# A new order of work on every engine in the first part of a vision-tower kernel

**Profile.** The page is one execution under the profiler, slowest core; times in us unless marked ns, Lnnn a source line. Parts: engine busy times, 40 slices in busy tenths (PEclk is TensorE's granted clock), DMA queues, the critical chain, the costliest instruction groups (busy, mean ns, idle before and its releaser), DMA issues.

```text
span 1465.4 us, 61995 instructions
## 1 busy us (share of the span) xinstructions
PE 1231.6 (84%) x24796; PEld 862.1 (59%) x24796; DVE 840.2 (57%) x3768; ACT 683.4 (47%) x1911; POOL 852.9 (58%) x1222
## 2 busy tenths in 40 slices
PE   3899889898989898988888886089988999889983
PEld 2777677676767676766777665045544444444441
DVE  2776776766756767677667775134444444444441
ACT  3444444434433444344344441057666666656661
POOL 1255555555554545555555555227777777777777
PEclk9988998989967989899799997589999999999997
DMA  3222222222211212222222211354444444444430
GB/s 68 49 52 54 52 51 56 50 51 54 52 48 43 59 47 55 54 54 53 51 53 53 52 44 26 119 148 125 127 123 117 128 116 130 121 124 124 124 97 1
DMA packets 100016, 110.09 MB, mean 75 GB/s; under 512 B 21952, under 2 KB 71783, under 8 KB 99728
## 3 DMA queue, kind: packets, MB, share of 16 engines
q1 hardware_dynamic: 79760, 88.45, 22.6%
q0 software_dynamic: 19968, 17.66, 4.6%
HBM read 67.48 MB, written 25.39 MB: 63 GB/s over the span
## 4 chain that ended last, share of the span: by engine, by line
PE 45%; issue 21%; POOL 15%; DVE 13%; SPq 3%; DMA 2%; ACT 1%; POOLq 0%; DVEq 0%
POOL out L532 15%; PE score_ps L1019 9%; PE score_ps L1115 4%; DVE probs L769 4%; PE front_ps L1071 4%; PE qkv_ps L1061 3%; PE qkv_ps L1055 3%; DVE sent L791 3%; PE front_ps L986 3%; PE qkv_ps L995 3%; PE score_ps L1029 2%; PE score_ps L1123 2%; PE score_ps L1104 2%; PE qkv_ps L999 2%; PE qkv_ps L1048 2%
## 5 line engine op out<-in xcount | busy, mean ns | idle before, releaser
L532 POOL DMA_INDIRECT out<-result,rows x368 | 371.0, 1008 | 162.7 <-issue 113.2
L505 POOL DMA_INDIRECT scratch<-sent,dest x256 | 258.7, 1011 | 73.1 <-issue 63.8
L490 POOL TENSOR_TENSOR rstd<-var,minus_half 128x4 f32<-128x4 f32 x64 | 66.5, 1040 | 311.4 <-DVE var L740 311.4
L664 ACT ACTIVATE hidden<-score_ps,weights 128x512 f32<-128x512 f32 x368 | 223.1, 688 | 50.8 <-PE score_ps L1180 50.8
L769 DVE TENSOR_TENSOR probs<-score_ps,decay_mask 128x512 f32<-128x512 f32 x256 | 159.1, 683 | 103.9 <-PE score_ps L1019 95.8
L595 ACT ACTIVATE heads_T<-score_ps 128x256 f32<-128x256 f32 x64 | 24.6, 384 | 361.7 <-PE score_ps L1115 361.7
L1180 PE MATMUL score_ps<-x_T,weights 64*128 64x256 f32 x1472 | 186.2, 393 | 0.0
L1192 PE MATMUL qkv_ps<-hidden,weights 128*64 128x512 f32 x736 | 178.2, 605 | 0.0
L1180 PEld LDWEIGHTS score_ps<-x_T,weights 64*128 64x128 f32 x1472 | 136.2, 189 | 29.1 <-issue 16.4
L924 DVE TENSOR_TENSOR scaled<-rows 128x256 f32<-128x256 f32 x92 | 39.1, 425 | 192.1 <-DMA rows<-scratch 192.1
L1115 PE MATMUL score_ps<-probs,v_pad 64*32 64x64 f32 x8192 | 128.9, 260 | 13.4 <-issue 12.2
(11 more groups left out here) (150 smaller groups left out, 2307.6 us busy)
## 6 DMA issues: line engine op xcount, KB each, us to landing
weights<-in_bucket_weights SPq DMA_DIRECT2D x92, 388.0 KB, 3.7
xin<-in_x SPq DMA_DIRECT2D x128, 128.0 KB, 2.8
qk_heads<-qk_T SPq DMA_DIRECT2D x256, 64.0 KB
rows<-scratch SPq DMA_DIRECT2D x92, 140.0 KB, 2.2
out<-result,rows POOLq DMA_INDIRECT x368
scratch<-sent,dest POOLq DMA_INDIRECT x256
scratch<-padding_sb SPq DMA_DIRECT2D x29, 140.0 KB, 2.1
padding_sb<-in_padding SPq DMA_DIRECT2D x1, 140.0 KB, 2.2
```

The source lines that it names most:

```text
L490: gp.tensor_tensor(rstd[two(u)][:, :], var[:, :], minus_half[:, :], ALU.pow).then_inc(rstd_done, 1)
L505: gp.indirect_dma_start(out=scratch[:, :], out_offset=bass.IndirectOffsetOnAxis(ap=dest[two(y)][:, b:b + 1], axis=0), in_=sent[y.slot][:, ...
L532: gp.indirect_dma_start(out=out.rearrange("b t c -> (b t) c"), out_offset=bass.IndirectOffsetOnAxis(ap=ids, axis=0), in_=result[two(k)][:, ...
L664: sc.activation(hidden[two(k)][n][:, :].rearrange("p (q i t) -> p i q t", q=2, i=2), up_ps[:, 2 * (n // 2):2 * (n // 2) + 2, 2 * P * (n % ...
```

**Old kernel.**

| what | value |
|---|---|
| median of 3 runs | 1466.1 us (1463.93 to 1468.17) |
| the profiled execution, its own time | 1467.16 us |
| its span in the profile | 1465.4 us |
| TensorE matmul (PE) busy | 1231.6 us, 84% of the span |
| TensorE weight load (PEld) busy | 862.1 us, 59% |
| VectorE (DVE) busy | 840.2 us, 57% |
| GpSimd (POOL) busy | 852.9 us, 58% |
| ScalarE (ACT) busy | 683.4 us, 47% |
| PE busy in the stretch 500 to 700 us (first part) | 175.39 of 200 us |
| granted TensorE clock in the same stretch | 0.92 of full speed |

**Task.**

```python
# h: (8, 4096, 64) float32
h = silu(x_flat) @ W_base.T + b_base + sigmoid(x_flat[..., None] * bases).flat @ W_spline.T + b_spline

q, k, v = split_heads(layernorm(h) @ w_qkv)          # 8 heads of 8 channels
for each chunk of 128 tokens:
    scores = (q_i @ k_i.T) * mask                    # mask: decay with distance, causal
    o_i    = scores @ v_i + (q_i * q_dec) @ S
    S      = blk * S + (k_i * k_dec).T @ v_i
h = h + o @ w_proj + b_proj

xf = layernorm(h)
top_w, top_i = top_k(xf @ Wg + bg, 2); top_w = softmax(top_w)
h = h + sum over the two experts e of top_w[e] * (gelu(xf @ W1[e] + b1[e]) @ W2[e] + b2[e])
```

**Patch.** The orders inside a step change on TensorE, VectorE, ScalarE and GpSimd. On TensorE the input projection goes ahead of `turn_h2`, the embedding's two halves go between the tiles of the scores, the gate goes behind the outer products, and the counting goes behind the carry. On VectorE the choice of experts and the placing move one stage later (from w to z and from z to y) and to other places in the step. `embed_T` and `member` get a second buffer. The gate's result moves from a bank of `score_ps` to the upper half of a bank of `qkv_ps`. Places where only an index `[two(u)]`, `[two(v)]` or `[two(z)]` is added are left out below.

```diff
-        embed_T = sb("embed_T", [P, 2 * CHUNK])
+        embed_T = [sb(f"embed_T{s}", [P, 2 * CHUNK]) for s in range(2)]
-        member = sb("member", [P, TILES, NB], BF16)
+        member = [sb(f"member{s}", [P, TILES, NB], BF16) for s in range(2)]
-        GATE, H = slice(0, TILES * (EXPERTS + 1)), slice(0, TILES * C)
+        GATE, H = slice(2 * CHUNK, 2 * CHUNK + TILES * (EXPERTS + 1)), slice(0, TILES * C)
...
@@ gpsimd, step
-                if z.exists:
-                    find_pair(z)
                 if u.exists:
                     deviation(u)
                 if z.exists:
                     number_tokens(z)
                 if y.exists:
                     send(y, (0, 1))
+                if z.exists:
+                    find_pair(z)
+                if y.exists:
+                    send(y, (2, 3))
                 if w.exists:
                     h2_deviation(w)
-                if y.exists:
-                    send(y, (2, 3))
                 if z.exists:
                     weigh_pair(z)
...
@@ scalar, copy_embed and step
-                if v.back(1).exists:
-                    act.wait_ge(kv_ready, v.back(1).count(1))
+                if v.back(2).exists:
+                    act.wait_ge(kv_ready, v.back(2).count(1))
...
                 if w.exists:
+                    square_h2(w)
+                if w.exists:
                     copy_h2(w)
-                    square_h2(w)
                 if u.exists:
                     copy_qkv(u)
+                if v.exists:
+                    copy_embed(v)
+                if f.exists:
+                    for n in range(3):
+                        features(f, n)
                 if z.exists:
                     gap_tanh(z)
-                if f.exists:
-                    features(f, 0)
-                if v.exists:
-                    copy_embed(v)
                 if a.exists:
                     copy_heads(a)
-                if f.exists:
-                    features(f, 1)
-                    features(f, 2)
...
@@ vector, own_heads, find_member and step
                     dve.wait_ge(mid_ready, u.count(1))
+                    if u.back(2).exists:
+                        dve.wait_ge(gate_ready, u.back(2).count(1))
...
-                if z.back(1).exists:
-                    dve.wait_ge(counted, z.back(1).count(1))
+                if z.back(2).exists:
+                    dve.wait_ge(counted, z.back(2).count(1))
...
                 if u.exists:
                     deviations(u)
-                if w.exists:
-                    gate_spread(w)
+                if y.exists:
+                    place(y)
                 if u.exists:
                     decay_qk(u)
                 if z.exists:
-                    find_member(z)
+                    gate_experts(z)
                 if a.exists:
                     for r in range(4):
                         mask_scores(a, r)
-                if w.exists:
-                    gate_experts(w)
                 if u.exists:
                     own_heads(u, 0)
+                if z.exists:
+                    find_member(z)
+                if w.exists:
+                    gate_spread(w, u)
+                if u.exists:
+                    own_heads(u, 1)
                 if a.exists:
                     add_attention(a)
-                if u.exists:
-                    own_heads(u, 1)
-                if z.exists:
-                    place(z)
...
@@ tensor, project_in, scores, gate, embedding and step
                 if u.back(1).exists:
                     pe.wait_ge(state_done, u.back(1).count(1))
+                if u.back(3).exists:
+                    pe.wait_ge(spread_step, u.back(3).count(SPREAD, 1))
...
-            def scores(a, w, u):
-                pe.wait_ge(heads_loaded[two(a)], a.nth(2, 4 * 16))
-                if a.back(1).exists:
-                    pe.wait_ge(heads_copied, a.back(1).count(1))
-                    pe.wait_ge(h2_done, a.back(1).count(1))
-                if w.exists:
-                    pe.wait_ge(spread_step, w.count(SPREAD, 1))
-                if u.exists:
-                    pe.wait_ge(h_copied, u.count(1))
-                for b in range(TILES):
+            def scores(a, u, b):
+                if b == 0:
+                    pe.wait_ge(heads_loaded[two(a)], a.nth(2, 4 * 16))
+                    if a.back(1).exists:
+                        pe.wait_ge(heads_copied, a.back(1).count(1))
+                        pe.wait_ge(h2_done, a.back(1).count(1))
+                    if u.exists:
+                        pe.wait_ge(h_copied, u.count(1))
...
                 for q in range(2):
-                    at = 2 * (EXPERTS + 1) * q
-                    last = te.matmul(score_ps[:, 2, at:at + 2 * (EXPERTS + 1)], h2_T[:, CHUNK * q:CHUNK * (q + 1)],
+                    at = GATE.start + 2 * (EXPERTS + 1) * q
+                    last = te.matmul(qkv_ps[:, 0, at:at + 2 * (EXPERTS + 1)], h2_T[:, CHUNK * q:CHUNK * (q + 1)],
...
-            def embedding(v, w):
-                pe.wait_ge(feat_done, v.count(3))
-                if w.exists:
-                    pe.wait_ge(h2_copied, w.count(1))
-                for n in range(2):
-                    for j in range(2):
+            def embedding(v, n):
+                if n == 0:
+                    pe.wait_ge(feat_done, v.count(3))
+                    if v.back(3).exists:
+                        pe.wait_ge(h2_copied, v.back(3).count(1))
+                for j in range(2):
...
                 if u.exists:
                     turn_h(u)
-                if w.exists:
-                    turn_h2(w, u)
-                if y.exists:
-                    count_group(y)
                 if u.exists:
                     project_in(u)
                 if w.exists:
-                    gate(w)
-                if v.exists:
-                    embedding(v, w)
+                    turn_h2(w, u)
+                for n in range(2):
+                    if a.exists:
+                        scores(a, u, 2 * n)
+                        if n == 0:
+                            scores(a, u, 1)
+                    if v.exists:
+                        embedding(v, n)
                 if a.exists:
-                    scores(a, w, u)
+                    scores(a, u, 3)
                 if u.exists:
                     outer(u)
-                if z.exists:
-                    rank(z)
+                if w.exists:
+                    gate(w)
                 if a.exists:
                     heads(a)
                 if u.exists:
                     carry(u)
+                if y.exists:
+                    count_group(y)
+                if z.exists:
+                    rank(z)
                 if a.exists:
                     project(a)
```

More of the change, by code:

```diff
@@ L561, in copy_embed @@
                 act.wait_ge(embed_ready, v.count(1))
-                if v.back(1).exists:
-                    act.wait_ge(kv_ready, v.back(1).count(1))
-                sc.activation(embed_T[:, :], front_ps[:, 0, EMBED], ACT.Identity, bias=embed_bias[:, 0:1])\
+                if v.back(2).exists:
+                    act.wait_ge(kv_ready, v.back(2).count(1))
+                sc.activation(embed_T[two(v)][:, :], front_ps[:, 0, EMBED], ACT.Identity, bias=embed_bias[:, 0:1])\
                     .then_inc(embed_done, 1)
@@ L793, in add_attention, with gate_spread @@
                 last.then_inc(h2_done, 1)
-            def gate_spread(w):
+            def gate_spread(w, u):
                 mean = gate_sb[:, :, EXPERTS]
@@ L799, in gate_spread @@
                     dve.wait_ge(gate_step, w.back(1).count(GATED, 2))
-                ve.tensor_copy(gate_sb[:, :, :], score_ps[:, 2, GATE].rearrange("p (b k) -> p b k", b=TILES))\
+                ve.tensor_copy(gate_sb[:, :, :], qkv_ps[:, 0, GATE].rearrange("p (b k) -> p b k", b=TILES))\
                     .then_inc(spread_step, 1)
@@ L838, in find_member @@
                 dve.wait_ge(pair_step, z.count(PAIR, 3))
-                if z.back(1).exists:
-                    dve.wait_ge(counted, z.back(1).count(1))
-                ve.tensor_tensor(member[:, :, :], bc(bucket_keys_sb[:, :], TILES, NB),
+                if z.back(2).exists:
+                    dve.wait_ge(counted, z.back(2).count(1))
+                ve.tensor_tensor(member[two(z)][:, :, :], bc(bucket_keys_sb[:, :], TILES, NB),
                                  key[:, :].unsqueeze(2).to_broadcast([P, TILES, NB]), ALU.is_equal)\
@@ L849, in place @@
                 ve.tensor_tensor(picked[:, :, :], rank_ps[:, 0, RANK].rearrange("p (b n) -> p b n", b=TILES),
-                                 member[:, :, :], ALU.mult).then_inc(picked_done, 1)
+                                 member[two(z)][:, :, :], ALU.mult).then_inc(picked_done, 1)
                 dve.wait_ge(picked_done, z.count(1))
@@ L992, in project_in @@
                     pe.wait_ge(state_done, u.back(1).count(1))
+                if u.back(3).exists:
```

(51 more changed lines are left out.)

**Forecast.** The prediction took TensorE to set the pace in the first part. From 1466 us it took 66 us for two closed waits and added 16 us for the heads' wait for the masks: 1416 us, between 1388 and 1450 us.

**Effect.** Change in run time: -2.4%.

The changed kernel takes 1423.8 us (median of 10 runs, 1414.52 to 1430.04), the kernel before in the same comparison 1464.07 us. The ratio is 0.9759, with a 95% interval of 0.9713 to 0.9804: 2.4% faster. The profiled execution took 1428.95 us and its span is 1427.2 us; before they were 1467.16 and 1465.4 us. Both profiled executions are among the slower ones of their kernel (for the kernel before 1.6% above its fastest, 1444.03 us), so the two traces are compared with each other and not with the medians.

The account below looks back on a forecast made before the run.

Parts of the forecast that it names:

- two closed waits: TensorE's idle gaps ahead of turn_h2 and ahead of the carry both close: 64 x 1.03 = 66 us gained.
- the masks would give back: Choice of experts now stands between decays and masks on VectorE, so the heads wait: 0.25 us a step, 16 us lost.
- The carry's wait closes with the choice of experts out of the way: TensorE's gap ahead of the carry, waiting for state_mid from VectorE, closes: 16.8 us, 0.30 us a step.
- The wait ahead of turn_h2: TensorE's gap while add_attention runs closes entirely, filled by the input projection: 40.6 us in 56 steps, 0.73 us a step.
- The heads will wait about 0.25 us a step for the masks: TensorE's heads wait for VectorE's masking, now behind the choice of experts: 16 us in all.
- The rest is only moved, and a second buffer costs nothing: Gate, counting and ranking only move, no work is added; second buffers for embed_T and member cost nothing.
- The other side: Decays, experts and masks become the step's longest path; heads wait about 1.3 us: 64 us more, near 1480 us; slower's chance 0.11.

**Why the prediction came true, and where its account did not.**

The forecast was 1416 us (1388 to 1450); 1423.8 us was measured. Its sum was 66 us from two closed waits, less 16 us that the masks would give back.

The main cause of the measured gain is not the closing of the two waits as such: with both closed and nothing else, the kernel before took 1465.8 us against 1458.3 us in the same comparison (ratio 1.0048), no gain at all. By the runs, the gain has two parts of about the same size. With the choice of experts alone moved out of the way of the carry, the kernel before took 1433.3 us, 25 us less (ratio 0.9832). The whole change with only `turn_h2` put back ahead of the projection took 1412.4 us in the same comparison, so the rest of the change (the places of embedding, gate and counting, the second buffers, and the orders on the other engines, with another place for the choice of experts) gained 20.9 us more. The whole change, with the projection's new place, gained 40.3 us in its own comparison: that place, which was to gain the most, added nothing. Which item of the rest gains is shown in part only.

The two traces account for the same gain otherwise. Over 57 steps TensorE's waits for VectorE fell from 60.9 to 8.8 us, 52.1 us; the same matmuls were busy for 7.8 us longer (696.0 to 703.8 us), and idle time in which TensorE waited for no semaphore rose by 6.3 us; 52.1 - 7.8 - 6.3 = 38.0 us, and the steps are 37.9 us shorter. The sum is right, but it does not say what each closed wait is worth, for the busy time moves with the waits.

- *The carry's wait closes with the choice of experts out of the way.* Right. The 17.8 us that TensorE waited ahead of the carry, while VectorE chose the experts first, went to zero, in the changed kernel and in the run that made this edit alone. Its worth was put at 19 us (64 steps at 0.30 us); alone it measured 25 us, with an interval of about 14 to 34 us that includes the 19.
- *The wait ahead of turn_h2, which turns the rows that VectorE's add_attention writes, closes, and is worth 47 us.* The input projection was put into this gap. The wait closed, as the prediction said. That it is worth its length is the step that failed. Done alone on the kernel before, together with the order on VectorE that it needs, it made the kernel 0.8% slower (ratio 1.0081): the same matmuls were busy for 761.3 instead of 696.0 us, at a mean granted clock of 0.79 instead of 0.90. With both waits closed it took 32.5 us more than with the carry's wait alone closed. Undone alone in the changed kernel, it cost nothing: 1412.4 us and a ratio of 0.9636, where the changed kernel has 0.9759 in another comparison. There 41.1 us of waiting came back, but busy time fell by 31.4 us and idle time without a semaphore by 19.3 us. The sum treated the time of a matmul as fixed, and it isn't here.
- *The heads will wait about 0.25 us a step for the masks.* Right in kind, and half in size: 8.8 us in 57 steps, 0.15 us a step; the wait in the clean step is 0.27 us, but in steps at the lower of the two clock levels (1.2 instead of 2.4 GHz) TensorE comes later and doesn't wait.
- *The rest is only moved, and a second buffer costs nothing.* The sum had nothing for it, and it is worth about 20.9 us, as above; between the traces of those two runs 10.5 us are busy time and 11.3 us idle time without a semaphore. The place of the embedding is one part of it: with the scores in one run and the embedding behind them, the changed kernel took 1448.6 us (ratio 0.9918).
- *The other side: decays, experts and masks become the longest path.* It did not come: the heads' wait stayed at 8.8 us.

So the time was forecast within 8 us by a sum in which the largest term, 47 us, was worth nothing and the worth of the rest was missing. The one made up for the other, and that was luck.

What moves the clock is shown in part. In the changed kernel TensorE often falls to the lower level right behind an idle stretch in the middle of the scores (L1021; L1058 are the outer products, L1119 the second half of the heads):

```profile
488.11 0.45 PE L1021 MATMUL score_ps<-qk_heads 8*64 8x64 f32 x20
489.51 0.36 PE L1021 MATMUL score_ps<-qk_heads 8*64 8x64 f32 x12 [0.96 <-issue]
489.81 0.80 PE L1051 MATMUL qkv_ps<-state,decay_diag 128*128 128x256 f32 x2
490.54 1.97 PE L1058 MATMUL qkv_ps<-v_pad,k_dec 64*128 64x64 f32 x16
...
503.76 1.11 PE L1058 MATMUL qkv_ps<-v_pad,k_dec 64*128 64x64 f32 x16
...
649.85 0.30 PE L1119 MATMUL score_ps<-probs,v_pad 64*32 64x64 f32 x3 [1.02 <-issue]
...
657.07 1.11 PE L1058 MATMUL qkv_ps<-v_pad,k_dec 64*128 64x64 f32 x16
```

After 0.96 us of idle time in the scores the outer products take 1.97 us; a step later, without it, 1.11 us; and after 1.02 us in the heads they take 1.11 us too. Over the 57 steps there are 15 such stretches of over 0.4 us in the scores, and behind 11 of them the next outer products took 1.97 us; behind the 7 in the heads they always took 1.11 us. In the kernel before they took 1.8 us or more behind 7 of 9 in the scores and 3 of 10 in the heads. So it also matters where in the step TensorE stands idle. Three forms of the changed kernel had only 17 to 18 us of idle time without a semaphore instead of 36.0 us, and all three had a higher clock: turn_h2 ahead of the projection (0.94), the same with the counting in its wait (0.94), and the changed order with a wait of 1 us put ahead of the projection (0.98), which has no stretch of over 0.4 us in the scores. But the kernel before with both waits closed has a mean clock of 0.80, with some 50 spells at the lower level in its 57 steps, and hardly any such stretch (14.4 us in all), and with the embedding behind unbroken scores 51.5 us of them went with 0.91. What makes the clock fall in general therefore stays open. The Trainium skill, "TensorE: Matmul & The Clock Gate", section "What's actually happening", says that the lower level is the default and that activity releases it. The two levels agree with these records; but of the forms in this paragraph the one that idled most, 79 us in its 57 steps, had the highest clock.

The idle stretches within an unbroken run of matmuls have no semaphore in them. Both programs fetch instructions by DMA all along (queue, packets, MB, share):

```profile
q8 instruction: 197, 3.23, 1.0%
```

That is 16 KB a packet; in the DMA records 155 of these packets land in the 57 steps, 2.7 in a step. In the ten traces of this case all 172 idle stretches over 0.4 us without a semaphore end 1.2 to 2.1 us after such a packet has landed, while waits for VectorE in the kernel before end anywhere from 0.2 to 5.5 us after one. This points to the supply of instructions; no run here took that supply away, so it is argued and not shown. The Trainium skill, "Runtime: NRT & Kernel Launch", section "Instruction fetch mechanics", says that the sequencer fetches blocks of 16 KiB while it executes and that this is mostly hidden. The packets' size agrees, and if these stretches are that, so does the rest: 20 of the 155 packets have such a stretch behind them in the kernel before, 31 in the changed one.

The gate's place, the counting's place, the second buffers and the orders on ScalarE and GpSimd were not tried one by one. That the gate and the counting moved away from the scores may be why closing the wait ahead of turn_h2 cost less clock in the changed kernel (0.88) than in the kernel before (0.79); this is open.

**What to carry to other kernels.**

Before a closed wait is counted at its full length, compare the mean granted clock and the busy time of the same matmuls at both ends: here 41 us of waiting removed cost 65 us of busy time in one order of work and 31 us in another. Account for a stretch as busy time, semaphore waits and idle time without a semaphore, over the same number of steps; a term that doesn't fit shows at once. Of two closable waits, test each alone, for their sum can hide that one of them loses; and test what is "only moved" too, for here it was worth as much as the wait that paid.

**What the runs showed of the hardware.**

A TensorE that waits more can be done sooner: with 60.3 us of waiting put into 57 steps, the same matmuls were busy for 646.4 instead of 703.8 us, at a mean granted clock of 0.98 instead of 0.88, and the kernel took 1408.5 us where the form without that wait took 1423.8 us. The forms of this one kernel, with nearly the same matmuls in another order, had mean clocks between 0.75 and 0.98 in their 53 to 57 steps. And in all ten traces, idle time of TensorE without a semaphore ended 1.2 to 2.1 us after a 16 KB packet of instructions had landed.
